# Which engine writes place and weight into rows that GpSimd sends to routed lists

### What is the reference?

```python
xn = layernorm(x)
# attention: u = 27 queries of largest sum |q| per head, causal softmax, zeros for the rest
sel_attn = softmax(take(where(causal, q @ k.T * scale, -inf), index))
attn = zeros_like(q).at[index].set(sel_attn @ v) @ Wo + bo
# experts: distance of the projected token to 8 centroids, top 2, softmax weights
h = gelu(einsum('bnd,edf->bnef', xn, W1) + b1)
y = einsum('bnef,efd->bned', h, W2) + b2
out = x + attn + einsum('bne,bned->bnd', comb, y)
```

### What does the change do?

Two functions on VectorE, `meta_a` and `meta_b`, make the copies that GpSimd made. `meta_a` follows `base` of the same batch; `meta_b` is made two batches ahead, at the end of a step, and waits there for the ring place of list b. GpSimd keeps its waits for the loads and for the copies, and no longer waits for the weights, the ring or the addition.

```diff
             def scatter_a(b):
                 i, n = b.n % RA, b.n * TC
-                if b.after(RA):
-                    g.wait_ge(a_sent[i], 32 * (b.n // RA))
-                g.tensor_copy(row_a[:, i, :, D:BW], k.meta[:, n:n + TC, 0, :]).then_inc(a_meta, 1)
                 g.wait_ge(a_loaded[i], 16 * (b.n // RA + 1))
-                g.wait_ge(based, b.upto())
                 g.wait_ge(a_meta, b.upto())
...
             def scatter_b(b):
                 i, n = b.n % RB, b.n * TC
-                if b.after(RB):
-                    g.wait_ge(b_sent[i], 32 * (b.n // RB))
-                g.tensor_copy(row_b[:, i, :, D:BW], k.meta[:, n:n + TC, 1, :]).then_inc(b_meta, 1)
                 g.wait_ge(b_loaded[i], 16 * (b.n // RB + 1))
                 g.wait_ge(b_meta, b.upto())
...
-            g.wait_ge(weights_made, 1)
...
-                if b.n == SN // TC:
-                    g.wait_ge(weights_made, 2)
...
+            def meta_a(b):
+                v.tensor_copy(row_a[:, b.n % RA, :, D:BW], k.meta[:, b.n * TC:(b.n + 1) * TC, 0, :]).then_inc(a_meta, 1)
+
+            def meta_b(b):
+                i = b.n % RB
+                if b.after(RB):
+                    v.wait_ge(b_sent[i], 32 * (b.n // RB))
+                v.tensor_copy(row_b[:, i, :, D:BW], k.meta[:, b.n * TC:(b.n + 1) * TC, 1, :]).then_inc(b_meta, 1)
...
             weights(0, SN)
+            v.wait_ge(weights_made, 1)
+            for n in range(2):
+                meta_b(first.plus(n))
             maxes(first)
...
                     base(b.plus(-1))
+                    meta_a(b.plus(-1))
...
                 if b.n == 6:
                     tables()
+                if b.plus(2).n == SN // TC:
+                    v.wait_ge(weights_made, 2)
+                if b.plus(2).exists:
+                    meta_b(b.plus(2))
             batches(step)
             base(last_batch)
+            meta_a(last_batch)
```

### What does the profiler show before the change?

The page is one execution under the profiler, slowest core; times in us unless marked ns, Lnnn a source line. Parts: engine busy times, 40 slices in busy tenths (PEclk is TensorE's granted clock), DMA queues, the critical chain, the costliest instruction groups (busy, mean ns, idle before and its releaser), DMA issues. The chain is left out here.

```text
span 697.3 us, 15987 instructions
## 1 busy us (share of the span) xinstructions
PE 546.7 (78%) x4770; PEld 429.1 (62%) x4770; DVE 459.0 (66%) x1420; ACT 457.9 (66%) x1226; POOL 423.8 (61%) x505
## 2 busy tenths in 40 slices
PE   1699899415588998877883089999999997989991
PEld 0244344103455666554551089999999997989991
DVE  3345667883367777556551068998888897787882
ACT  0599789302477888677671077887888886777870
POOL 4466757756266666666665406776667376666664
PEclk9999899755589999999895589999999999999996
DMA  1379966205666654545657227447645446354540
GB/s 51 84 220 278 356 177 205 78 2 177 211 189 178 173 144 155 169 141 161 163 147 244 73 88 227 116 129 229 193 147 172 155 117 233 107 176 156 175 147 15
DMA packets 103842, 110.82 MB, mean 159 GB/s; under 512 B 13133, under 2 KB 87056, under 8 KB 103754
## 3 DMA queue, kind: packets, MB, share of 16 engines
q1 hardware_dynamic: 93642, 88.64, 43.4%
q0 software_dynamic: 10112, 21.14, 8.6%
HBM read 68.02 MB, written 43.53 MB: 160 GB/s over the span
## 5 line engine op out<-in xcount | busy, mean ns | idle before, releaser
L1545 ACT ACTIVATE experts_h<-experts_ps_h,slots_w 128x256 f32<-128x256 f32 x312 | 129.3, 465 | 50.4 <-PE experts_ps_h L1486 28.0
L1466 POOL DMA_INDIRECT partial_scratch<-experts_y_rows,experts_dest x78 | 90.3, 1158 | 66.8 <-DVE experts_y_rows L1591 39.9
L1462 POOL DMA_INDIRECT out<-experts_y_rows,experts_dest x78 | 88.6, 1136 | 51.1 <-DVE experts_y_rows L1591 25.4
L1570 DVE TENSOR_TENSOR experts_h_lo<-experts_h,experts_h_hi 128x512 fp32r<-128x512 f32 x156 | 101.3, 684 | 8.1 <-ACT experts_h_hi L1550 8.0
L1550 ACT ACTIVATE experts_h_hi<-experts_h 128x512 fp32r<-128x512 f32 x156 | 98.7, 632 | 4.9
L1484 PE MATMUL experts_ps_h<-experts_x_hi,slots_w 128*128 128x256 f32 x312 | 95.0, 305 | 6.8 <-DVE experts_x_lo L1561 3.7
L1198 ACT ACTIVATE attend_probs<-attend_ps_s,attend_minus_max 108x256 f32<-108x256 f32 x128 | 59.7, 478 | 61.2 <-DVE attend_minus_max L1074 61.1
L1484 PE MATMUL experts_ps_y<-experts_h_hi,slots_w 128*128 128x256 f32 x312 | 95.7, 307 | 3.0 <-DVE experts_h_lo L1570 3.0
L1018 POOL DMA_INDIRECT rows_b_scratch<-attend_row_b,kept_place x64 | 64.9, 1015 | 39.2 <-POOL attend_row_b L1014 24.4
L1486 PE MATMUL experts_ps_h<-experts_x_hi,slots_w 128*128 128x256 f32 x312 | 88.6, 284 | 0.0
L1486 PE MATMUL experts_ps_y<-experts_h_hi,slots_w 128*128 128x256 f32 x312 | 88.3, 283 | 0.0
(11 more groups left out here) (205 smaller groups left out, 1320.6 us busy)
## 6 DMA issues: line engine op xcount, KB each, us to landing
experts_rows<-rows_a_scratch SPq DMA_DIRECT2D x39, 258.0 KB, 2.8
slots_w<-w_scratch SPq DMA_DIRECT2D x18, 516.0 KB, 5.3
slots_w<-w_scratch SPq DMA_DIRECT2D x18, 512.0 KB, 4.4
w_scratch<-project_w_split SPq DMA_DIRECT2D x16, 512.0 KB, 4.3
attend_idx_row<-idx_scratch SPq DMA_DIRECT2D x32, 216.0 KB
experts_rows<-rows_b_scratch SPq DMA_DIRECT2D x39, 130.0 KB, 2.3
experts_partial<-partial_scratch SPq DMA_DIRECT2D x39, 128.0 KB, 2.2
early_x_in<-in_L_attn_x SPq DMA_DIRECT2D x16, 256.0 KB, 3.2
```

The source lines that it names most:

```text
L1462: g.indirect_dma_start(out=out_d, out_offset=bass.IndirectOffsetOnAxis(ap=dest[:, r, h_:h_ + 1], axis=0), in_=y_rows[:, r, h_, :], in_offs ...
L1466: g.indirect_dma_start(out=k.partial_dram[:, :], out_offset=bass.IndirectOffsetOnAxis(ap=dest[:, r, h_:h_ + 1], axis=0), in_=y_rows[:, r, ...
L1545: last = act.activation(h[:, i, c, :], ps_h[i][:, c, :], ACT.Gelu, bias=bias[:, n, c:c + 1])
L1570: v.tensor_tensor(h_lo[:, i, part, :], h[:, i, part, :], h_hi[:, i, part, :].bitcast(F32), ALU.subtract).then_inc(h_made, 1)
```

### How long did it take before?

| | |
|---|---|
| median of 3 runs | 699.52 us (693.95 to 700.41) |
| profiled execution | 699.15 us, its span 697.3 us |
| granted TensorE clock, mean | 0.902 |
| busy PE / VectorE / ScalarE / GpSimd | 78% / 66% / 66% / 61% |
| L1018, sends to list b, x64 | 64.9 us busy, 39.2 us idle before them |
| L1005, sends to list a, x64 | 63.1 us busy, 37.5 us idle before them |
| first transpose of `experts` (L1480) | 401.49 us from the span's start |

### What was predicted before the run?

The prediction took GpSimd's chain of copies, waits and sends to bound the attention stage. The stage would end near 363 instead of 394 us, up to 31 us, of which 27 were taken: 672 us, range 664 to 686.

### What happened to the run time?

The changed kernel takes 662.62 us (median of 10 runs, 659.56 to 665.93) against 698.3 us for the kernel before (10 runs, 693.66 to 700.41): 35.7 us less, a ratio of 0.95 with a 95% interval of 0.9469 to 0.9532. The profiled execution took 662.34 us, its span is 660.6 us, the mean granted clock 0.92.

What follows compares the result with a forecast made beforehand.

Steps and rivals of the forecast that it cites:

- GpSimd sets pace and end of the attention stage: Attention stage: GpSimd needs 3.25 us per pair of sends, 6.5 us per batch, with 18.4 us of backlog after the last addition.
- The copy and the wait for it are 1.0 us per pair: GpSimd in the attention stage: removing copy and wait leaves about 2.55 us per pair of sends, 5.1 us per batch.
- About 5.4 us per batch: Attention stage after the change: one batch takes about 5.4 us instead of 5.95 us.
- The last addition near 359 us: End of the attention stage: the last addition to the rows of list a moves from 374.6 to about 359 us.
- One copy and one pair of sends behind it, 3.5 us: After the last addition: one small copy and one pair of sends, about 3.5 us where there were 19.4.
- Of up to 31 us I take 27: Attention stage: gain cut from up to 31 to 27 us, for slower sends or VectorE's wait on list b's ring.
- The experts stay: After the attention stage: the 7.5 us to the first expert transpose and the experts' own time stay unchanged.
- VectorE's copies show little: VectorE in the attention stage: two small copies more per batch, each like a 0.17 us reciprocal, little of it showing.
- the deduction of 4 us: Attention stage: 27 us taken of up to 31, since slower sends or VectorE's new wait may hold the period.
- The rival in the forecast: VectorE waits 1.3 us per batch for list b's sends: period 6.7 us, kernel about 708 us; chance of slower 0.03.

### Why was the prediction right in its mechanism and 9 us short in its size?

The main cause, shown: in the kernel before, which took 698.3 us, GpSimd's chain of copy, wait and two indirect sends of rows set the end of the attention stage, and 0.5 us of every pair of sends was lost because the wait for the copy's own signal stood on an instruction of its own between copy and send. Writing that wait first instead of last, with no work moved, gave 671.0 us; that alone is 27.3 us, of the 35.7 us that the whole change brought. Putting such a copy and wait back on GpSimd in the changed kernel gave 698.05 us with the wait written last and 674.8 us with it written first. The change removes this wait together with the copy; the rest of its gain, by subtraction 8.4 us (671.0 to 662.6), goes with the copy of 0.2 us and the 0.28 us behind it, up to the point where VectorE's loop becomes the limit. Putting just these two back cost 12.2 us (662.6 to 674.8); why that is more than 8.4 us no run shows.

- *GpSimd sets pace and end of the attention stage, 3.25 us per pair of sends; the last 18.4 us, from the last addition of attention output to the last send, are its backlog.* Right. With deeper rings of staged rows the last addition came at 354.7 instead of 374.6 us and the kernel took 700.7 us: nothing won while the sends end at the same time.
- *The copy and the wait for it are 1.0 us per pair; taking them away leaves 2.55 us.* Right as a sum: sends now follow one another after 0.30 us. But a batch takes GpSimd 5.25 and not 5.1 us, since the first of the two sends of list a now takes about 1.16 us. Not seen was that the 0.8 us behind the copy is not the price of a signal to oneself: 0.28 us is, and 0.5 us hung on where the wait stood.
- *About 5.4 us per batch.* Right: 188.0 to 354.9 us over 31 steps is 5.38. In the steady part the additions stand 5.25 us apart.
- *The last addition near 359 us.* Mis-sized by 4.1 us: measured 354.9. The sum's own terms give 190.0 + 31 x 5.4 = 357.4; the other 1.6 us stand there only for a slow start, and the average of 5.4 us already held that (measured 5.38 with it). Another 2.0 us is the first addition, at 188.0 instead of 190.0; in the six other kernels that were run it lies between 188.3 and 190.8, so it may well be spread and not the change's doing. The last 0.5 us is the 5.38 for 5.4.
- *One copy and one pair of sends behind it, 3.5 us.* Right: 354.9 to 358.4.
- *Of up to 31 us I take 27, for slower sends or VectorE's new wait on the ring of list b.* This is the step that failed: 4 us were taken off with no more behind them than one longest send of 1.25 us, and nothing of the kind was lost, since the period came out as the sum had it (5.38 us for 5.4). Of the two reasons the first did occur: the sends of list a took 1.046 us on average instead of 0.986, the longest 1.23. It cost nothing that shows, because they kept up: the first send of a batch started 1.28 to 1.34 us after its addition in all 32 batches. The second reason did not occur. VectorE's list of waits in the stage after the change (who waited for whom: us in total, times, longest) has no send in it; the two that belong to the stage and cost most are waits for TensorE:

```profile
DVE attend_row_a L1102 <- PE attend_ps_end L1325: 36.9, 31, 2.9
...
DVE attend_o_t L1073 <- PE attend_ps_o L1298: 3.7, 4, 2.1
```

- *The experts stay.* They took 293.8 instead of 295.8 us from their first transpose to the end. The six other kernels that were run, with this part also left alone, have 294.0 to 298.0 us, so these 2 us cannot be told from spread.
- *VectorE's copies show little.* Right: the additions stand 5.25 us apart where the kernel before, with only that wait written first, has about 5.14. That is 0.1 us per batch, some 3 us over the stage, which the change pays.

So the mechanism was right and two terms were mis-sized: the deduction of 4 us, which measured nothing, and the last addition, which came 4.1 us earlier than forecast. Added up by the spans of the two profiled executions: 27 forecast, 4 of deduction that did not come about, 4.1 for the earlier last addition, 2.0 in the experts, less 0.9 for a longer step from the last send to the first transpose (7.5 to 8.4 us), with 0.5 of rounding, is 36.7 us; the spans fell from 697.3 to 660.6. Of this, the 2.0 us of the first addition and the 2.0 us of the experts can be luck. The forecast said 672 us, its range ended at 664 us, and the median is 662.6. It started from the 699.5 us of three runs; ten runs of the kernel before gave 698.3, which is why the medians differ by 35.7 us.

The rival in the forecast, VectorE standing 1.3 us per batch in the wait for the ring, did not occur: the copies for list b are made two batches ahead, and no send stands in VectorE's list of waits.

### What carries over to other kernels?

Where an engine waits for its own result before a transfer that it starts itself, look at the gap between the two in the timeline, and at which wait is on the transfer and which stands ahead of it. Here the wait written first ended up on the transfer; writing first the wait that is met last moved no work and brought 27 us. Making the small copy one step earlier, so that no wait is left open, brought 31.5 us on the same engine (666.2 us), nearly as much as moving it to another. And where the traces show the chain that sets the end, a deduction from the sum needs a row that gives its size; a general doubt made this forecast 4 us worse.

### What did the runs show of the hardware that was not expected?

An indirect send on GpSimd started 0.28 us after the end of a copy on the same engine when its only open wait was its own, and 0.78 to 0.81 us after it when that wait stood on a separate instruction. This held in five kernels, two with the short gap and three with the long one, for writes into the row and into a tile that nobody reads. When VectorE's copy is what releases the send, the wait also standing on an instruction of its own, the gap was again 0.78 us (after the change, a copy ended at 351.59 and the send started at 352.37). The runs show the place of the wait as the cause. The trace also records the separate wait instructions, which the views of the profile leave out: in the kernel before, such a wait ended 0.05 to 0.08 us after the copy, once the copy's signal was there, and the send started 0.73 us after the wait's end. With the own wait written first, the separate wait had ended before the copy did, in the steady part mostly by 2.6 to 2.9 us. What fills the 0.73 us the runs do not show. The Trainium skill, page "Perfetto Trace Analysis", section "DMA Instruction — SWDGE (GPSIMD)", says that such a transfer is decoded and pushed into a wait queue, where it waits for its semaphores. By its section "Sequencer-only Instruction (DRAIN, etc)", an instruction that the sequencer handles by itself holds up the decoding of the next until it is done. If the separate wait is of that kind, the send's decoding falls behind the signal in one case and ahead of it in the other, and the traces agree in sign, with 0.5 us between them; neither section has a figure for it.

TensorE's full clock came back at different times behind the pause between attention and experts. Before, TensorE stood still for 27 us, and the granted clock, 0.50 (the lower level, 1.2 GHz) at the first transpose at 401.5, was 0.64 in the stretch from 405 to 407 and 1.00 (2.4 GHz) from 407 on. After the change it stood still for 12 us, and the clock was 0.50 up to 376, 0.74 from 376 to 378 and 1.00 from 378 on, 9 to 11 us after the first transpose at 366.8. The length of the pause does not decide it: in the changed kernel with a spare copy put back on GpSimd and its wait written last, which took 698.1 us, TensorE stood still for 29 us, and the clock, 0.50 up to 411, was 0.66 from 411 to 413 and 1.00 from 413 on, 10 to 12 us after the first transpose at 401.2. Why was not tried.
